# Attention output product with nodes along the columns, and first attention loads issued in the node stage

## The edit

The output product is turned: the sums of k and v are stationary (64 columns a head, once the values and once the divisor repeated 64 times), and the nodes stream through, 500 at a time. The two heads lie in the two column halves of the array. The output is then already the way round that is stored, so the transposes and their copies go. The scale of q is computed along the columns, by a product of the squares with a block matrix of ones (`t`, instead of `n` for q), and DVE divides on whole 128x500 tiles. The first loads of the attention stage (three weights, rf, three node tiles) are issued in the node stage ahead of its last two tiles; five node tiles instead of three are in flight; the last y stores are waited for at the end of the attention stage. In the output stage GpSimd begins its index tables after a first wait.

```diff
+T_COLS = [(0, 500), (500, 250), (750, 250), (1000, 250)]
+Q_PLAN = [T_ALL + [("p", 1, 0, 0, 12)],
+          [("p", 1, 0, 12, MM), ("p", 1, 1, 0, 6), ("out", 0, 0), ("p", 1, 1, 6, 12)],
+          [("p", 1, 1, 12, MM), ("out", 0, 1), ("p", 1, 2, 0, 12)],
...
+LAST_Q = [T_ALL, [("out", 0, 0), ("wo", 0)], [("out", 0, 1), ("wo", 1)], [("out", 1, 0), ("wo", 2)],
+          [("out", 1, 1), ("wo", 3)], [("out", 2, 0), ("wo", 4), ("wo", 5)], [("out", 2, 1), ("wo", 6), ("wo", 7)]]
...
-                def output(c, h):
...
-                    pe.wait_ge(s_sc, j * NU + NT + 4 * c + 6)
-                    for i in range(nt):
-                        for f in range(NF):
-                            ins = nc.tensor.matmul(acc[h][0:TR, i * DV:(i + 1) * DV], qf[:, h, f, i * TR:(i + 1) * TR],
-                                                   kv[:, h, f, :], start=(f == 0), stop=(f == NF - 1))
+                def output(c, m):
...
+                            pe.wait_ge(s_ot, j * 3 + 3 + c)
+                    pe.wait_ge(s_sc, j * NU + NT + 4 * c + 2 * m + 4)
+                    for f in (m, 2 + m):
+                        for part in range(2):
+                            for h in range(2):
+                                rows = slice(DH * h, DH * h + DH)
+                                ins = nc.tensor.matmul(acc[part][rows, 0:size], kv[:, h, f, DH * part:DH * part + DH],
+                                                       qf[:, h, f, 0:size], start=(f == 0), stop=(f == 3),
+                                                       tile_position=(0, DH * h), skip_group_check=True)
...
+                def divided(c):
+                    o, size = chunk(c)
+                    num, den, scale = acc[0][:, 0:size], acc[1][:, 0:size], ot[:, o:o + size]
...
+                    nc.vector.tensor_tensor(den, den, scale, ALU.mult).then_inc(s_z, 1)
+                    nc.vector.tensor_scalar(den, den, Z_MIN, None, ALU.max).then_inc(s_z, 1)
+                    nc.vector.reciprocal(den, den).then_inc(s_z, 1)
+                    nc.vector.tensor_tensor(scale, den, scale, ALU.mult).then_inc(s_z, 1)
+                    nc.vector.tensor_tensor(scale, num, scale, ALU.mult).then_inc(s_ot, 1)
...
+                    nc.tensor.matmul(bank[:, 0:size], hones[:, :], sq[:, o:o + size], start=True, stop=True
...
-                    for i in range(CH[c][1]):
-                        ins = nc.tensor.transpose(bank[:, i * TR:(i + 1) * TR], ob[:, i, :], ident[0:TR, 0:TR])
...
 # node stage, SP
-            with sp.Fori(0, NT // 2) as i:
+            with sp.Fori(0, NT // 2 - 1) as i:
+                two_tiles(i)
+            for m in (1, 2, 0):
+                sp.dma_start(early.w_raw[:, m, :], qkv[m][0]).then_inc(early.s_raw[m], 16)
...
+            for t in range(3):
+                sp.wait_ge(s_xs[t % 2], 16 * (t // 2 + 2))
+                sp.dma_start(early.x_in[t], xt_scr[t, :, :]).then_inc(early.s_x[t], 16)
+            two_tiles(NT // 2 - 1)
...
-                sp.wait_ge(s_ys[s], (NT // 2 + 1) * 16)
 # attention stage, SP
-            for t in range(NT):
-                if t >= 3:
-                    sp.wait_ge(s_xl, t - 2)
-                sp.dma_start(x_in[t % 3], xt_scr[t, :, :]).then_inc(s_x[t % 3], 16)
+            for t in range(3, NT):
+                if t >= 5:
+                    sp.wait_ge(s_xl, t - 4)
+                sp.dma_start(x_in[t % 5], xt_scr[t, :, :]).then_inc(s_x[t % 5], 16)
 # attention stage, ACT and DVE: the node tiles are split before the matrix of rf and the weights of v and q
 # output stage, GpSimd
+            pool.wait_ge(s_olo, 1)
             nc.gpsimd.iota(iota_t[:, :, :].bitcast(I32), pattern=[[0, CPT], [1, NT]], base=0,
```

More of the change, by code:

```diff
@@ L38, with __init__, node_stage @@
 LN_EPS = 1e-5
-def node_stage(nc, x, edges, dst_rows, gnn_w, y_scr, xt_scr, at_scr):
+class Early:
+    def __init__(self, nc, ctx):
+        self.w_raw = ctx.enter_context(nc.sbuf_tensor("a_wraw", [P, 3, D], F32))
+        self.qf = ctx.enter_context(nc.sbuf_tensor("a_qf", [P, 2, 4, 500], F32))
+        self.vt = ctx.enter_context(nc.sbuf_tensor("a_vt", [P, N], F32))
+        self.s_raw = [ctx.enter_context(nc.semaphore(f"a_weights_loaded{m}")) for m in range(3)]
+        self.s_rf = ctx.enter_context(nc.semaphore("a_rf_loaded"))
+        self.s_x = [ctx.enter_context(nc.semaphore(f"a_x_loaded{s}")) for s in range(5)]
+        self.s_ys = [ctx.enter_context(nc.semaphore(f"n_y_stored{s}")) for s in range(2)]
+        self.rf_in = self.qf[:, 0, 0, 0:256].rearrange("p (m a d) -> p m a d", m=2, a=2)
+        self.x_in = ([self.qf[:, s, 2:4, :].rearrange("p f n -> p (f n)") for s in range(2)]
+                     + [self.vt[:, 0:KD * TR]])
+def node_stage(nc, x, edges, dst_rows, gnn_w, y_scr, xt_scr, at_scr, qkv, rf, early, wide):
     with ExitStack() as ctx:
@@ L57, in node_stage @@
         ident = sb("n_ident", [P, P], F32)
+        part = KD * D
+        w_hi = wide[:, 0:part].rearrange("p (k n) -> p k n", k=KD)
+        w_lo = wide[:, part:2 * part].rearrange("p (k n) -> p k n", k=KD)
+        xt_even = wide[:, 2 * part:2 * part + 2 * KD * TR].rearrange("p (a k n) -> p a k n", a=2, k=KD)
         xin_p = [sb(f"n_xin{s}", [P, D], F32) for s in range(2)]
@@ L61, in node_stage @@
         xn = [sb(f"n_xn{s}", [TR, D], F32) for s in range(2)]
-        xt = [sb(f"n_xt{s}", [P, 2, KD, TR], F32R) for s in range(2)]
+        xt = [xt_even, sb("n_xt1", [P, 2, KD, TR], F32R)]
         xraw = [sb(f"n_xraw{s}", [P, KD, TR], F32) for s in range(2)]
         w_raw = [sb(f"n_wraw{s}", [P, D], F32) for s in range(2)]
-        w_hi = sb("n_whi", [P, KD, D], F32R)
-        w_lo = sb("n_wlo", [P, KD, D], F32R)
         ysb_p = [sb(f"n_y{s}", [P, D], F32) for s in range(2)]
@@ L131, in node_stage @@
         s_ye = sem("n_y_evacuated")
-        s_ys = [sem(f"n_y_stored{s}") for s in range(2)]
+        s_ys = early.s_ys
         s_xr = sem("n_xt_copied")
@@ L166, in _, with two_tiles @@
                 sp.sem_inc(s_xs[s], 16)
-            with sp.Fori(0, NT // 2) as i:
+            def two_tiles(i):
                 for s in range(2):
@@ L172, in _ @@
                                  xraw[s][:, :, :].rearrange("p k n -> p (k n)")).then_inc(s_xs[s], 16)
-                    nxt = sp.snap((i * 2 + s + 2) % NT)
+                    nxt = sp.snap((i * 2 + s + 2) % NT) if not isinstance(i, int) else (i * 2 + s + 2) % NT
                     sp.wait_ge(s_xn, i * 2 + s + 1)
@@ L186, in _ @@
                                  ysb_p[s][:, :]).then_inc(s_ys[s], 16)
+            with sp.Fori(0, NT // 2 - 1) as i:
+                two_tiles(i)
+            for m in (1, 2, 0):
+                sp.dma_start(early.w_raw[:, m, :], qkv[m][0]).then_inc(early.s_raw[m], 16)
+                if m == 1:
+                    for a in range(2):
+                        sp.dma_start(early.rf_in[:, :, a, :], rf.rearrange("(m p) d -> p m d", p=P)
+                                     ).then_inc(early.s_rf, 16)
+            for t in range(3):
+                sp.wait_ge(s_xs[t % 2], 16 * (t // 2 + 2))
+                sp.dma_start(early.x_in[t], xt_scr[t, :, :]).then_inc(early.s_x[t], 16)
+            two_tiles(NT // 2 - 1)
             sp.wait_ge(s_x[0], (NT // 2 + 1) * 16)
@@ L506, with attention_stage @@
 Z_MIN = 1e-6
-def attention_stage(nc, xt_scr, wq, wk, wv, rf, o_scr, wide, wo):
+def attention_stage(nc, xt_scr, wq, wk, wv, rf, o_scr, wide, wo, early):
     with ExitStack() as ctx:
@@ L519, in attention_stage @@
         wo_t = wide[:, 0:2 * KD * D].rearrange("p (a k n) -> p a k n", a=2, k=KD)
-        w_raw = sb("a_wraw", [P, 3, D], F32)
+        w_raw = early.w_raw
         wt = sb("a_wt", [P, 3, 2, KD, P], F32R)
@@ L523, in attention_stage @@
         kt = sb("a_kt", [P, 2, N], F32R)
-        vt = sb("a_vt", [P, N], F32)
+        vt = early.vt
         sq = sb("a_sq", [P, N], F32)
@@ L530, in attention_stage @@
         kh = [sb(f"a_kh{s}", [TR, 2, 2 * M], F32R) for s in range(2)]
-        qf = sb("a_qf", [P, 2, NF, 500], F32)
-        rf_in = qf[:, 0, 0, 0:4 * DH].rearrange("p (m a d) -> p m a d", m=2, a=2)
+        qf = early.qf
+        rf_in = early.rf_in
         bd32 = qf[:, 1, :, :].rearrange("p f n -> p (f n)")[:, 0:2 * M]
@@ L537, in attention_stage @@
               for s in range(2)]
-        x_in = [qf[:, s, 2:4, :].rearrange("p f n -> p (f n)") for s in range(2)] + [vt[:, 0:KD * TR]]
+        turned = qt[:, :, :].rearrange("p a n -> p (a n)").bitcast(F32)
+        x_in = early.x_in + [turned[:, s * KD * TR:(s + 1) * KD * TR] for s in range(2)]
         vl = sb("a_vl", [TR, NT, 2, DV], F32R)
         vh = sb("a_vh", [TR, NT, 2, DV], F32R)
-        kv = sb("a_kv", [P, 2, NF, DV], F32)
+        kv = sb("a_kv", [P, 2, NF, 2 * DH], F32)
         kvt = vt[0:DV, 0:4 * M].rearrange("v (h n) -> v h n", h=2)
-        ob = sb("a_o", [TR, 4, P], F32)
         ot = sb("a_ot", [P, N], F32)
         es = sb("a_exp", [TR, 2, NT, 2], F32)
-        zt = sb("a_z", [TR, 4, 4], F32)
```

(144 more changed lines are left out.)

46 lines of the change are left out of this document (14 added, 32 removed).

## The program it belongs to

```python
def _phi(x, rf, m):
    norms_sq = jnp.sum(x * x, axis=-1, keepdims=True)
    proj = jnp.einsum('bhtd,md->bhtm', x, rf)
    scale = jnp.exp(-norms_sq * 0.5) / math.sqrt(m)
    return jnp.concatenate([jnp.cos(proj), jnp.sin(proj)], axis=-1) * scale
Q, K, V = (heads(wq), heads(wk), heads(wv))      # 16 heads of 64; x is layer-normed
Qf = _phi(Q, rf, m)                              # m = 256, so 512 features a head
Kf = _phi(K, rf, m)
KV = jnp.einsum('bhnd,bhnv->bhdv', Kf, V)
QKV = jnp.einsum('bhnd,bhdv->bhnv', Qf, KV)
K_sum = jnp.sum(Kf, axis=2)
Z = jnp.maximum(jnp.einsum('bhnd,bhd->bhn', Qf, K_sum)[..., None], 1e-06)
out = (QKV / Z).transpose(0, 2, 1, 3).reshape(B, T, D)
return out @ wo.T
```

## Baseline

| | |
|---|---|
| median of 3 runs | 1609.15 us (1609.03 to 1614.34) |
| profiled execution | 1611.27 us, span 1609.5 us |
| PE / weight loads / DVE / ACT busy | 87% / 69% / 61% / 45% of the span |
| mean granted PE clock | 0.922 |
| last store of the node stage, first load of the attention stage | issued at 323.21 and 326.35 us |
| PE busy, 460 to 540 us, and the clock | 76.27 of 80 us, 0.98 |
| PE busy, 1130 to 1160 us, and the clock | 25.29 of 30 us, 0.50 |
| L1224 (output product), whole stage | 1280 instructions, 162.0 us busy |
| store of the last attention pass | issued at 1180.11 us |

### Profiler output for the unedited kernel

How to read it: one execution, slowest core, us unless ns; L and a number is a source line. 1 busy time by engine, 2 the same in 40 slices (tenths; PEclk the granted TensorE clock), 3 DMA queues, 4 the chain that set the end, 5 groups by cost and what they waited for, 6 DMA issues and landing times. The chain is left out here.

```text
span 1609.5 us, 28907 instructions
## 1 busy us (share of the span) xinstructions
PE 1394.9 (87%) x9668; PEld 1110.7 (69%) x9669; DVE 985.0 (61%) x1946; ACT 719.6 (45%) x1112; POOL 146.8 (9%) x254
## 2 busy tenths in 40 slices
PE   1898988948999999999999999999859995799993
PEld 1676776736786877868778687786758874566662
DVE  6777767745638476483764837548456666655553
ACT  3333232344545655465554665556420006555453
POOL 4443443400000000000000000000010000000000
PEclk9999999978999999998999999999569997999997
DMA  4212122160001010000100001001134546222121
GB/s 139 86 65 100 61 87 74 61 225 27 1 21 35 0 55 0 26 29 0 55 0 26 29 13 42 0 26 69 53 113 158 161 161 239 77 84 78 60 71 51
DMA packets 50743, 106.88 MB, mean 66 GB/s; under 512 B 16562, under 2 KB 31154, under 8 KB 50324
## 3 DMA queue, kind: packets, MB, share of 16 engines
q1 hardware_dynamic: 50708, 106.43, 19.4%
HBM read 74.17 MB, written 32.25 MB: 66 GB/s over the span
## 5 line engine op out<-in xcount | busy, mean ns | idle before, releaser
L1127 PE MATMUL a_psg<-a_x,a_wt 128*128 128x500 f32 (+1 forms) x1728 | 389.7, 374 | 17.3 <-DVE a_x L981 12.0
L1127 PEld LDWEIGHTS a_psg<-a_x,a_wt 128*128 128x128 f32 x1728 | 300.6, 199 | 83.5 <-issue 27.3
L842 ACT ACTIVATE a_qf<-a_r 125x512 f32<-125x512 f32 (+2 forms) x176 | 102.9, 585 | 177.1 <-PE a_psa L1224 114.5
L1224 PEld LDWEIGHTS a_psa<-a_kv,a_qf 128*125 128x125 f32 x1280 | 161.2, 207 | 9.1 <-issue 7.4
L1224 PE MATMUL a_psa<-a_kv,a_qf 128*125 128x65 f32 x1280 | 162.0, 289 | 4.8 <-ACT a_qf L843 4.8
L379 DVE TENSOR_SCALAR n_ohs<-n_iotas,n_edget 125x1256 bf16<-125x1256 int16 x236 | 130.7, 554 | 46.0 <-issue 29.8
L993 DVE SCALAR_TENSOR_TENSOR a_r<-a_u,a_psf 125x512 f32<-125x512 f32 (+2 forms) x176 | 110.5, 628 | 50.7 <-ACT a_u L831 49.3
L831 ACT ACTIVATE a_u<-a_psf,a_cround 125x512 f32<-125x512 f32 (+2 forms) x176 | 107.5, 643 | 61.0 <-PE a_psf L1167 40.5
L466 PE MATMUL n_psa<-n_ohd,n_ohs 125*128 125x75 bf16 x2320 | 105.4, 204 | 24.9 <-DVE n_ohd L382 19.6
L1466 PE MATMUL o_pso<-a_x,o_oh 128*125 128x512 f32 x480 | 116.9, 403 | 7.0 <-DVE o_oh L1384 7.0
L843 ACT ACTIVATE a_qf<-a_u,a_cquarter 125x512 f32<-125x512 f32 (+2 forms) x176 | 117.1, 665 | 0.0
(11 more groups left out here) (262 smaller groups left out, 2098.8 us busy)
## 6 DMA issues: line engine op xcount, KB each, us to landing
a_x<-at_scr SPq DMA_DIRECT2D x12, 625.0 KB, 8.7
at_scr<-n_at SPq DMA_DIRECT2D x50, 125.0 KB, 1.9
n_xin<-in_x_dram SPq DMA_DIRECT2D x12, 512.0 KB, 4.2
o_x<-in_x_dram SPq DMA_DIRECT2D x12, 512.0 KB, 4.0
a_x<-x_scr SPq DMA_DIRECT2D x12, 512.0 KB, 4.2
o_of<-o_scr SPq DMA_DIRECT2D x12, 500.0 KB, 5.8
y_scr<-n_y SPq DMA_DIRECT2D x10, 512.0 KB, 2.7
a_wraw<-in_wk_dram SPq DMA_DIRECT2D x10, 512.0 KB, 3.2
```

The source lines that it names most:

```text
L842: nc.scalar.activation(sin_out, rb[n % 2][0:rows, 0:size], ACT.Sin, scale=-TWO_PI)
L1127: ins = nc.tensor.matmul(bank[:, 0:size], wt[:, m, pw, k, :], xa[:, px, k, o:o + size], start=(n == 0), stop=(n == MM - 1))
L1224: ins = nc.tensor.matmul(acc[h][0:TR, i * DV:(i + 1) * DV], qf[:, h, f, i * TR:(i + 1) * TR], kv[:, h, f, :], start=(f == 0), stop=(f == N ...
```

## A guess before measuring

PE was taken as the limit in the middle passes (76.27 of 80 us busy), waiting at the stage's two ends. Terms summed as 1609 - 16 - 14 - 12 - 1 = 1566 us; the forecast said 1568, range 1535 to 1625.

## Timing with the edit

Slower: a run takes 4.6% more time than it did.

The changed kernel takes 1683.54 us as the median of 4 runs (1682.84 to 1686.09), against 1610.61 us for the kernel before (4 runs, three of them those of the table above): a ratio of 1.0457 with a 95% interval of 1.0434 to 1.0479. It is slower by 73 us.

A forecast was written before the change was run, and what follows sets the result against it.

The forecast's parts named there:

- the term for the seven passes ahead of the last: Middle passes of the attention stage: transposes and waits for the divided tile go, 2 us off in 7 passes, 14 us.
- The size of the new product: Output product in a middle pass: 8 x 2.25 us = 18 us if column halves overlap, against about 17.5 us before.
- the risk named in the forecast: Output product: column halves do not overlap on f32, 36 us a pass, about 1710 us; slower by over 0.5%: chance 0.20.
- Head of the stage: Start of the attention stage: earlier loads and splitting end the k projections near 345 or 346, 16 us off.
- Last pass: Last attention pass: output starts after two angle units instead of four, tail of transpose and copy goes, 12 us off.
- Index tables of the output stage: Output stage: early tables give 1 or 2 us, counted as 1 us in the sum.

## Review

### Why the prediction was wrong

The forecast was 1568 us with a range of 1535 to 1625; the kernel took 1683.5 us. The main cause of the loss is that the new way of dividing and scaling put two long latencies between TensorE and its PSUM banks (the accumulator memory that its products go to): the divide in each of the eight passes, and a late read of the scale in seven of them. With the reciprocal replaced by a copy the changed kernel took 57.8 us less, with ScalarE reading the scale products ahead of the sines 42.2 us less, and with both 95.9 us less (1587.6 us, faster than the kernel before by 1.35%, interval 1.0 to 1.7%), although TensorE's work was the same in all of them.

- **The step that failed** was the term for the seven passes ahead of the last, which took the change as worth what it does to TensorE's own work: "3 us less a pass, less some switching and DVE time, so 2 us in 7 passes". The DVE time was given no size. The kernel before took a reciprocal of 125x4 in 0.18 us; the changed kernel takes one of 128x500 in 3.29 us and one of 128x250 in 1.73 us, so 6.25 ns for each further column, where a copy of the same tile costs 1.04 ns (686 and 426 ns). The five dependent steps hold both accumulators for 6.2 us, and the next chunk's product waits: 4.1 us a pass in two waits, where the old wait for the divided tile was 1.6 us. VectorE's queue is held up too, so the scaling of v, which the next projection waits for, is late: another 4.1 us in a pass, 2.8 us with the copy. In the kernel before, that wait did not show in such a pass; the order of the pieces in a pass changed as well, and how much of the remaining 2.8 us is due to it was not tested.
- **The second wait was not seen at all.** The scale of q became four products through PSUM, three of them in the banks of the projections. ScalarE read them behind two units of sines and cosines and a table load of 1.28 us; TensorE stood for 5.2 us a pass. The forecast has no term for these products and does not ask when their banks come free. TensorE's own time for them is no loss: 2.5 us a pass, where the sums of squares of q that they replace took 2.3 us. With the reads moved ahead the wait was 1.5 us.
- **The clock made both dearer.** The granted clock of a middle pass was 0.92 of full speed instead of 0.97; after the wait of 5.2 us twelve projections ran in 5.36 us, about 0.45 us each, with a granted clock of 0.50, the lower of the two levels (1.2 GHz), where they otherwise take 0.24 us. With the same instructions TensorE was busy 98.7 us a pass in the changed kernel and 94.4 us with both waits shortened. One such pass, profiled in both kernels, lost 10.3 us to idling and 3.5 us to a longer busy time, 13.8 us. From the squares of k to the seventh store the loss was 90.4 us: 79.9 us in six middle passes and 10.5 us ahead of the first store.
- **The size of the new product was right,** and the risk named in the forecast did not come about. The forecast was 18 us a pass, on the assumption that the two column halves of the array work at the same time, and 36 us if they do not. They do overlap: a 500-column chunk's eight pairs of instructions for one half of the features take 3.57 us, and a pass takes 18.1 us at full clock (measured with the copy and the early reads; 19.6 us in the changed kernel, 18.2 us for the product before). That the sum came so close is in part luck: the row of ten transposes of 128 columns in 1.25 us gives 0.98 ns a column and not the 0.9 taken, which would have made 19.5 us; 160 old instructions at 3.61 us for 32 are 18.05 us and not 17.5; and 1568 is 2 us above the forecast's own sum, 1566. None of this is near the size of the miss. The Trainium skill says in "TensorEngine Tiling (Array Packing)", under Key Properties, that tiles operate independently and can run matmuls in parallel; the trace agrees, 0.45 us for a pair of halves where a single full-width instruction takes 0.46 us. The Trainium skill says in "FP8 and Floating Point Precision", under TensorE Precision Notes, that true FP32 makes four passes through the array; the trace fits this: a full-width matmul of 500 plain f32 columns has two instructions of about 0.46 us, 0.92 us in all, close to four times the 0.24 us of a 500-column projection, whose operands the kernel declares in the reduced type float32r.
- **Even so, nothing was to be gained in such a pass.** The forecast was 2 us off each; with the copy and the early reads it took 100.1 us on average, against 99.3 us before. The transposes of the divided tile went (1.6 us busy, and 1.6 us of waiting), but TensorE still waited 2.8 us for the scaled v and 1.5 us for the scale banks.
- **Head of the stage:** issuing the first loads early and keeping more tiles in flight was to take off 16 us; 15.0 us were measured. With the issue of these loads put back alone the kernel took 10.5 us more, so the larger part is the early issue.
- **Last pass:** an earlier start of the output products, which ran at half clock, and no tail of transposes were to take off 12 us; 9.1 us were measured. The products took 24.1 us instead of 34.6 us, with a mean clock of the pass of 0.91 instead of 0.68, but not all at full clock: two groups of 16 took 3.57 us each, two more 5.27 and 6.51 us. Two waits of 5.4 and 5.7 us for the divided tile took part of the gain back; with the copy the pass lost another 8.8 us.
- **Index tables of the output stage:** 1 or 2 us off forecast, 6.0 us on measured. The wait put in on GpSimd does not start the tables early: they start 9.9 us after the last attention store with it and 3.7 us without it. Without it VectorE's first split takes 2.75 us instead of 1.20, but the time from the last attention store to the end is 6.7 us shorter, because with the wait VectorE stands 6.68 us for the tables. The forecast read the wait the wrong way round.

### What to carry to other kernels

When a result is turned so that a per-row factor becomes a full tile, price every elementwise step at the new shape before anything else: a step that was free on four columns, a reciprocal above all, can become a long link between TensorE and its accumulators. Then ask of every PSUM bank that the change fills who reads it and what stands ahead of that read in the reader's queue; equal work on TensorE says nothing about when the bank comes free. A wait inserted to keep an engine out of another's way must be checked against whoever needs its result.

### What the runs showed of the hardware

VectorE's reciprocal costs 6.25 ns for each further element of a partition on PSUM f32 data ((3291 - 1728) / 250), six times a copy of the same tile (1.04 ns). The Trainium skill says in "VectorE: DVE Perf Modes", in its walkthrough of the pipeline, that the reciprocal is an iterative divide with a repeat count of 8; the sixfold price measured here fits an iterated step in kind, and the measured figure is the one to plan with. The switch of ScalarE's function table cost 1.28 us and the next instruction followed at once (524.13, then 525.43 us). The loss at a wait can be more than the wait: TensorE's wait of 5.2 us was followed by 5.2 us at a granted clock of 0.50, and one of 2.4 us by 2.6 us at 0.50, while after one of 1.8 us the clock was 1.00. With ScalarE reading the scale products ahead of the sines one wait fell by 3.7 us and the average pass by 5.9 us.
